# Layer norms in one VectorE form: subtract the mean and multiply by the root together, half row by half row

## The edit

The mean is subtracted and the product with the root taken in one VectorE `tensor_scalar` with two scalars held one per partition, once per half row (two instructions per row and norm, in place of one). The ScalarE activations that made `centred` are gone, with their semaphores and the tile. The result now has the right sign, so the two copies out of PSUM lose scale=-1.0. The order of all other calls on every engine stays.

```diff
-            def centre(i, b, src):
-                act.wait_ge(s_ag[i], b + 1)
-                for j in range(NJ):
-                    last = nc.scalar.activation(centred[i // 2][b][:, j, :], src[:, j, :], ACT.Identity, scale=-1.0,
-                                                bias=mv[i][b][:, j, 0:1])
-                last.then_inc(s_ctr[i][b], 1)
...
-                drains(nc.scalar.activation(zT[b][:], product(f"zT{b}")[:, 0:T], ACT.Copy, bias=1.0, scale=-1.0), f"zT{b}")
+                drains(nc.scalar.activation(zT[b][:], product(f"zT{b}")[:, 0:T], ACT.Copy, bias=1.0), f"zT{b}")
...
-                drains(nc.scalar.activation(xT[s][:, row_columns(b)], product(f"xT{b}")[:, 0:SEQ], ACT.Copy, scale=-1.0),
+                drains(nc.scalar.activation(xT[s][:, row_columns(b)], product(f"xT{b}")[:, 0:SEQ], ACT.Copy),
                        f"xT{b}")
...
-            inv_rows_out(); qkv_weights_out(); centre_in(0); attn_weights_out(); centre_in(1); z_T_out(0)
-            centre_in(2); z_T_out(1); keys_out(0); centre_in(3); keys_out(1); values_out(0); values_out(1)
+            inv_rows_out(); qkv_weights_out(); attn_weights_out(); z_T_out(0)
+            z_T_out(1); keys_out(0); keys_out(1); values_out(0); values_out(1)
...
-            values_out(3); prob_T_out(5); centre_ffn(0); exps(6); exps(7); prob_T_out(6); x_T_out(0); prob_T_out(7)
-            centre_ffn(1); gate_exp(0); relu(4); centre_ffn(2); relu(0); relu(9); x_T_out(1); centre_ffn(3)
+            values_out(3); prob_T_out(5); exps(6); exps(7); prob_T_out(6); x_T_out(0); prob_T_out(7)
+            gate_exp(0); relu(4); relu(0); relu(9); x_T_out(1); 
...
+            def normalise(i, b, src, dst, copies):
+
+                dve.wait_ge(s_pow[i], b + 1)
+                for j in range(NJ):
+                    mean, inv_dev = moment(i, b, j)
+                    row = src[:, j, :] if copies == 1 else src[:, j, :].unsqueeze(1).broadcast_to([T, copies, C])
+                    last = nc.vector.tensor_scalar(dst[:, j], row, mean, inv_dev, ALU.subtract, ALU.mult)
+                return last
+
             def normalise_in(b):
-                dve.wait_ge(s_ctr[LN_IN][b], 1)
-                dve.wait_ge(s_pow[LN_IN], b + 1)
-                nc.vector.tensor_tensor(z[b][:], centred[0][b][:], by_tile(rstd[LN_IN][b][:], C), ALU.mult
-                                        ).then_inc(s_z, 1)
+                normalise(LN_IN, b, h[b], z[b], 1).then_inc(s_z, 1)
 
             def normalise_ffn(b):
-
-                dve.wait_ge(s_ctr[LN_FFN][b], 1)
-                dve.wait_ge(s_pow[LN_FFN], b + 1)
-                nc.vector.tensor_tensor(xn[b][:], centred[1][b][:].unsqueeze(2).broadcast_to([T, NJ, 2, C]),
-                                        rstd[LN_FFN][b][:].unsqueeze(2).unsqueeze(3).broadcast_to([T, NJ, 2, C]), ALU.mult
-                                        ).then_inc(s_xn, 1)
+                normalise(LN_FFN, b, h2[b], xn[b], 2).then_inc(s_xn, 1)
```

More of the change, by code:

```diff
@@ L153, in audio_tower @@
         pT = [sb(f"pT{b}", [T, NJ, SEQ]) for b in range(NB)]
-        centred = [[sb(f"centred{i}_{b}", [T, NJ, C]) for b in range(NB)] for i in (LN_IN, LN_FFN)]
         xn = [sb(f"xn{b}", [T, NJ, 2, C]) for b in range(NB)]
@@ L192, in audio_tower @@
         s_diag = sem("bn_diagonals_ready")
-        s_ctr = [[sem(f"ln{i}_centred{b}") for b in range(NB)] for i in range(3)]
         s_proj = sem("projection_centred_chain")
```

## The computation

```python
def _layernorm(x, axis=-1, eps=1e-05):
    m = jnp.mean(x, axis=axis, keepdims=True)
    v = jnp.var(x, axis=axis, keepdims=True)
    return (x - m) / jnp.sqrt(v + eps)

h = tok(x)      # 3-tap convolution of signs, batch norm: (32, 248, 64)
h = h + attn(_layernorm(h))
#   attn: h' = layernorm(h)*g + b; qkv; scores q k^T + relative bias; softmax * scale; v;
#         projection; layernorm * g2 + b2
h = h + ffn(_layernorm(h))
#   ffn: gate scores, top 2 of 8 experts, softmax over the two;
#        each expert: relu(x W1 + b1) W2 + b2, weighted and summed
```

## Where the time went without the edit

| | before |
|---|---|
| time, median of 3 runs | 65.97 us (65.73 to 66.11) |
| span of the profiled execution, slowest core (5) | 64.1 us |
| spans of the 8 cores | 61.9 to 64.1 us |
| mean granted TensorE clock of a core | 0.977 to 0.999 |
| TensorE busy | 55.9 us (87%) |
| VectorE busy | 47.0 us (73%) |
| ScalarE busy | 31.4 us (49%) |
| GpSimd busy | 12.9 us (20%) |

### One profiled run, no edit

The page is one execution under the profiler, slowest core; times in us unless marked ns, Lnnn a source line. Parts: engine busy times, 40 slices in busy tenths (PEclk is TensorE's granted clock), DMA queues, the critical chain, the costliest instruction groups (busy, mean ns, idle before and its releaser), DMA issues.

```text
span 64.1 us, 1459 instructions; the slowest of 8 cores (61.9 to 64.1 us)
## 1 busy us (share of the span) xinstructions
PE 55.9 (87%) x431; PEld 37.1 (58%) x431; DVE 47.0 (73%) x228; ACT 31.4 (49%) x101; POOL 12.9 (20%) x25
## 2 busy tenths in 40 slices
PE   5997999699999989999999999995999999997000
PEld 3776787567688769966554666441643554756000
DVE  0068788949376998999799899974899793999000
ACT  2601561499999895499965577700486000000000
POOL 2050149660003538352200000000000000260000
PEclk9999999999999999999999999999999999999975
DMA  0798899920000000000000012130359991000600
GB/s 0 192 172 144 111 246 215 176 87 10 0 5 0 0 0 0 10 0 0 0 0 5 5 61 73 59 119 25 119 181 253 213 200 30 0 0 0 124 2 3
DMA packets 4765, 4.55 MB, mean 71 GB/s; under 512 B 1625, under 2 KB 4630, under 8 KB 4758
## 3 DMA queue, kind: packets, MB, share of 16 engines
q1 hardware_dynamic: 4358, 4.20, 28.9%
q10 hardware_dynamic: 400, 0.27, 1.4%
HBM read 4.18 MB, written 0.29 MB: 70 GB/s over the span
## 4 chain that ended last, share of the span: by engine, by line
PE 47%; DMA 22%; DVE 8%; SPq 5%; issue 5%; ACT 2%; POOL 1%; DVEq 0%; POOLq 0%
PE bank L462 15%; DMA rowp<-in_by_row 11%; PE bank L476 10%; DMA cbc<-c_dram 9%; PE bank L418 7%; PE bank L400 4%; SPq L278 3%; DMA c_dram<-cT 3%; PE bank L389 2%; PE bank L407 2%; DVE prod L925 2%; DVE prod L933 2%; SPq L269 2%; PE bank L313 2%; PE bank L391 1%
## 5 line engine op out<-in xcount | busy, mean ns | idle before, releaser
L462 PE MATMUL bank<-xT,w_sb 64*128 64x248 f32 (+1 forms) x96 | 15.2, 454 | 0.0
L614 ACT ACTIVATE hid<-bank,part 128x248 f32<-128x248 f32 (+1 forms) x26 | 12.7, 532 | 4.6 <-PE bank L462 4.5
L476 PE MATMUL bank<-hid,w_sb 128*64 128x248 f32 (+1 forms) x104 | 14.2, 424 | 0.0
L916 DVE TENSOR_SCALAR hid<-bank,part 128x248 f32<-128x248 f32 (+1 forms) x22 | 11.7, 562 | 0.8 <-PE bank L462 0.6
L640 POOL TENSOR_TENSOR rstd<-vin,half 124x2 f32<-124x2 f32 x12 | 8.4, 708 | 14.9 <-DVE vin L762 7.5
L476 PEld LDWEIGHTS bank<-hid,w_sb 128*64 128x64 f32 x104 | 7.1, 137 | 6.2 <-issue 3.0
L462 PEld LDWEIGHTS bank<-xT,w_sb 64*128 64x128 f32 x96 | 8.6, 186 | 3.3 <-issue 1.0
L313 PE MATMUL bank<-const-bfloat16-1.0 128*128 128x256 bf16 x46 | 8.4, 315 | 0.8 <-PEq L1034 0.8
L313 PEld LDWEIGHTS bank<-const-bfloat16-1.0 128*128 128x128 bf16 x46 | 5.0, 114 | 2.6 <-issue 1.1
L670 POOL TENSOR_TENSOR total<-acc,prod 128x248 f32<-128x248 f32 x2 | 1.5, 736 | 25.1 <-DVE acc L948 24.9
L925 DVE SCALAR_TENSOR_TENSOR prod<-bank,part,cbc 128x248 f32<-128x248 f32 (+1 forms) x9 | 5.0, 558 | 1.4 <-PE bank L476 1.4
(11 more groups left out here) (99 smaller groups left out, 77.4 us busy)
## 6 DMA issues: line engine op xcount, KB each, us to landing
cbc<-c_dram SPq DMA_DIRECT2D x8, 124.0 KB, 3.8
cbc<-c_dram SPq DMA_DIRECT2D x4, 248.0 KB, 4.4
w_sb<-in_w1T SPq DMA_DIRECT2D x4, 128.0 KB, 6.0
w_sb<-in_w2T SPq DMA_DIRECT2D x1, 512.0 KB, 7.2
x_in<-in_x SPq DMA_DIRECT2D x4, 125.0 KB, 4.1
out<-o SPq DMA_DIRECT2D x4, 56.0 KB
part<-in_by_part ACTq DMA_DIRECT2D x1, 206.0 KB, 3.1
hankel<-in_table_rev SPq DMA_DIRECT2D x1, 162.8 KB, 7.2
```

The source lines that it names most:

```text
L462: last = nc.tensor.matmul(product(name)[:, cols], w1_sb[half_rows(e2), slot, :], xT[s][half_rows(e2), :], start=True, stop=True)
L476: last = nc.tensor.matmul(ps[C * e2:C * e2 + C, 0:cols.stop - cols.start], w2_sb[:, 2 * pair + e2, k, :], hid[2 * (SLOTS * s + slot) + e2] ...
L614: last = nc.scalar.activation(hid[2 * (SLOTS * s + slot) + e2][:], product(name)[:, cols], ACT.Relu, bias=b1_sb[:, unit:unit + 1])
L916: last = nc.vector.tensor_scalar(hid[2 * (SLOTS * s + slot) + e2][:], product(name)[:, cols], b1_sb[:, unit:unit + 1], 0.0, ALU.add, ALU.max)
```

## Timing with the edit

The kernel now needs 0.96% more time.

| | before | after |
|---|---|---|
| time, median of 17 runs each | 65.73 us (65.06 to 66.27) | 66.20 us (65.61 to 66.75) |
| ratio, 95% interval | | 1.0096 (1.0051 to 1.0140) |
| span of the profiled execution, slowest core | 64.1 us | 64.0 us |
| VectorE busy | 47.0 us | 48.4 us |
| ScalarE busy | 31.4 us | 27.8 us |

Some executions of any of these kernels have cores at a lower TensorE clock and take longer; the ratios here are taken over the other executions alone (so 1.0096 is not the ratio of the two medians), and in the first four experiments these are only one to three of each kernel.

What follows compares the result with a forecast made beforehand. The prediction took TensorE to bound the kernel wherever the change acts. Its terms summed to 65.97 + 0.15, about 66.1 us, 8 times in 10 between 65.5 and 66.7 us.

Steps and rivals of the forecast that it cites:

- A longer z of row 1 delays TensorE one for one.: At the front, z of row 1 precedes the value weights and keys' matmuls, so its added time reaches TensorE fully.
- By 0.1 to 0.2 us.: At the front, the claimed delay of TensorE from the longer z of row 1: 0.1 to 0.2 us.
- The removed ScalarE work gives little: TensorE has no gap from 12.2 to 40 us, fillers included, so earlier ScalarE copies give little; no size given.
- xn of row 0 costs nothing or nearly so.: Ahead of the expert layer, xn stands 0.2 us ahead of its transpose, so its 0.06 us more hardly costs.
- The other xn and VectorE's slip are absorbed in the expert stage.: Three xn are ready over 0.7 us early; VectorE's delay disappears in its 1.3 us wait for combine weights.
- The way to the other side: Ahead of xT's transposes, ScalarE's relu 0.5 us earlier outweighs the front's loss, ending at 65.5 us; faster by over 0.5%: 0.22.

Runs made afterwards that it cites:

- the first four experiments: Changed kernel with z of rows 0 and 1 old (66.59 us) or computed twice (1.0249); kernel before with only those z (67.21, 67.08 us) or only xn (66.3 us) new.

## Review

### Why the prediction was right in its number and wrong in several of its steps

The prediction was 66.1 us with a range from 65.5 to 66.7 us; the time is 66.20 us. It called "within 0.5%" the likeliest (0.45) and slower by over 0.5% less likely (0.33); measured was slower by 0.96% (0.51% to 1.40%), 0.63 us, where its sum had 0.15 us. That the two times lie 0.1 us apart is partly luck: the sum started from 65.97 us, the median of the first three runs of the kernel before, and over 17 runs that median is 65.73 us.

Main cause: VectorE's list of instructions ahead of the value weights, which the keys' first matmul on TensorE waits for. z of rows 0 and 1 stand in that list, each became two instructions, and the keys' first matmul came 0.55 us later after them (4.30 us for 3.75 from h of row 1) on the cores whose bias rows landed in time. With only these two rows given back the old form the time was 1.001 (0.9974 to 1.0046) of that before; with only these two in the new form the keys' matmul came 0.55 us later on five of eight cores, and on seven of eight everything from it to the copy of the first combine weights was as before.

- "A longer z of row 1 delays TensorE one for one." Right: with the pairs of both rows computed twice, TensorE came another 0.89 us later.
- "By 0.1 to 0.2 us." This term was mis-sized. A pair was put at 0.45 us and the old product at 0.318 us, the mean over the four rows, which hides that the product of row 1 is the long one: 0.45 us on the slowest core, 0.55 us on most. Measured on most cores: 0.55 us before and 0.86 us after, +0.31 us. The 0.86 us is 0.52 us of own work held up by GpSimd's two adds of h and the bias, which run at that moment; each of the two instructions ends just behind one add (0.06 and 0.05 us), where the single product ended behind the first (0.16 us). With the old product merely split in two halves the same row took 0.89 us, so it is the number of instructions that costs here.
- z of row 0 was not in the sum. This step failed by reading the chain of the slowest core only. On that core the bias rows landed late, GpSimd's add for row 0 waited 0.95 us for them and the root for row 1 stood behind it, and z of row 0 had slack: there 0.31 us of delay and not 0.55 would be right. On five of the eight cores of the same trace the rows came earlier, VectorE ran without waiting from row 0 to the value weights, and z of row 0 (+0.25 us) counted in full.
- "The removed ScalarE work gives little", as TensorE has no gap, fillers included. Nearly right, but work that fills a gap is not proof that nothing waits: 0.14 us came back between the first scores and the first transposes of probabilities. The second row's scores need a bank that ScalarE empties by copying values, and in ScalarE's list that copy stood behind the centring of row 3. These scores began 1.18 us after the first scores before, 1.05 us after the change. With the centring of rows 2 and 3 kept, the 0.14 us was gone.
- "xn of row 0 costs nothing or nearly so." The pair took 0.60 us, not the 0.48 us estimated. The 0.2 us between the product and its transpose was slack only in small part: after the change the transpose started 0.15 us behind the end of the pair, and it came 0.11 us later, counted from the start of xn; with that norm alone changed, 0.06 us reached the copy of the combine weights.
- "The other xn and VectorE's slip are absorbed in the expert stage." Right: from the first expert matmul to that copy it was 9.06 us before and after, and VectorE still waited 1.3 us for the combine weights on the slowest core.
- The way to the other side, ScalarE's relu 0.5 us earlier giving back more than the longer z lose, did not come: TensorE's weight loads ahead of the transposes of xn waited 0.37 and 0.73 us for ScalarE's relu before (the 1.1 us of the forecast) and as long after. On core 1, before and after:

```profile
33.60 0.20 PEld L428 LDWEIGHTS bank<-part,xn 124*128 124x128 f32 x2 [0.73 <-ACT hid L614]
...
34.16 0.20 PEld L426 LDWEIGHTS bank<-part,xn 124*128 124x128 f32 x2 [0.73 <-ACT hid L598]
```

So the sum is 0.55 - 0.14 + 0.06 = 0.47 us up to that copy on a core whose bias rows land in time, and 0.24 us less where they land as late as on that slowest core, of a measured 0.63 us (0.34 to 0.92). Whether the remaining 0.16 us or more is anything but the spread is open; the trip of the combine weights through DRAM behind it differs by over 1 us from core to core.

### What to carry to other kernels

Moving work from an idle engine into an instruction of a busy one is only free where that instruction is off the path; look at each of its places in the program, for here two of eight places decided. Read the chain on several cores: the slowest core of one execution can be the one where a late load hides the path that binds the others. Count the instructions as well as their length where another engine runs beside them: one product of a whole row was held up by one add of GpSimd, two of half a row by two.

### What the runs showed of the hardware

Undisturbed, one VectorE product over 128 elements per partition took 0.26 us, two over 64 each 0.33 us together, and two with two scalars per partition 0.51 us. The Trainium skill, Vector Engine (DVE) Microarchitecture Reference, "Measured stream behaviour on trn2", gives about 75 ns per instruction besides the elements; the 0.07 us more of the two products agrees. The other 0.18 us, for the form with two scalars, is this case's measurement.

Beside two GpSimd adds in a row (1.0 to 1.1 us together) the same three took 0.55, 0.89 and 0.86 us: the delay was 0.29 us for one instruction and 0.56 and 0.35 us for two. On core 1 the two plain half-row products ended at 11.38 us and the adds at 11.31 us, the pair with two scalars at 11.66 us and the adds at 11.61 us: each of the two instructions ended 0.05 to 0.08 us behind the end of one add, and what it does itself hardly shows in its time. The single product ended at 11.01 us, 0.16 us behind the first add and 0.30 us ahead of the second add's end. Where the pair began after the adds (one core of eight), it took 0.52 us.
